# A three-stage decoder kernel on 8 cores: other order in the opening and at the two layer norms, eleven cross units split in one instruction each, one output split instead of whole

## The chip, the cores and the metric

The kernel runs on the 8 cores of one Trainium2 chip, one batch element on each core. Every core reads the same weights, so nothing is exchanged. The metric is device microseconds of the slowest core, the median of several runs; the profile is of one more execution.

## What is computed

For x and ctx of 128 x 512 (f32) per core, three blocks with a layer norm behind each residual:

```python
# 1. decayed linear attention, 32 heads of 128 (8 groups of 4 heads here)
q, k, v = silu(x @ qkv_w.T)                    # per head
y = ((q @ k.T) * decay_of_head) @ v
z = sigmoid(x @ gate_w.T) * norm_w * rmsnorm(y)
x = layernorm(x + z @ out_w.T)
# 2. cross attention to ctx: 32 query heads, 8 key/value heads, rotary positions, mask
q, k, v = rope(x @ Wq), rope(ctx @ Wk), ctx @ Wv
x = layernorm(x + softmax(mask(q @ k.T / sqrt(128))) @ v @ Wo)
# 3. gated feed-forward of width 1376, integer weights with scales
x = layernorm(x + scale * ((silu(x @ w_gate.T) * (x @ w_up.T)) @ w_down.T))
```

## The kernel before, in words

**Units.** All weights are cut into 69 units of 512 x 512 (1 MB each, a few smaller at the end), listed in the order of use by `_stream`: for each group g of four heads `q, k, v, gate` and the `out` of the group before; then `kx0, out7, vx0, vx1`; then for the cross heads `qx0..7`, `kx1` and, four places later, `outx0..7`; then three `f_gate`/`f_up` pairs and three `f_down`. SyncE loads them in that order into a ring of 8 slots (`load_unit`, L371); a slot is loaded again when TensorE has used it. Units 0 to 3 come in pieces.

**Split and whole.** A unit is 4 chunks of 128 x 512. Most are *split*: ScalarE rounds raw to a high part (`hi_of`, L415) and VectorE subtracts it to get the low part (`lo_of`, L661), each in two instructions of 128 x 1024 (the halves), and TensorE then does 12 matmuls in the reduced format (high x high, low x high, high x low; L999). Units in `WHOLE` (L111) skip ScalarE and VectorE and cost TensorE 8 full f32 matmul instructions. `q0, k0, out7, outx0, outx1, outx6, outx7, qx0, kx1` are whole.

**Order of the engines.** Each engine has its program written out by hand. `ahead(name, less)` on ScalarE and VectorE converts halves up to a place some units ahead of `name` (`hi_until`, `lo_until`), in the cross part `HI_PLAN` and `LO_PLAN` say up to where in step i. Since these stand in the one instruction stream of an engine, a half that has not landed holds up what is behind it: in group g ScalarE has the first half of the next group's `k` ahead of this group's gate (tanh, L512), and the first half of the next group's `v` ahead of the square of y (L441), from which VectorE makes z (L685) and TensorE turns it (L1052) ahead of the next `k` projection.

**Small loads.** Behind `q3` SyncE issues the positions (64 KB, one row read for all 128 partitions) and the table of angles (256 KB, rows of 2 KB), behind `q4` the mask and the scales, behind `q5` ctx (`ANGLES_GROUP, MASK_GROUP, CONTEXT_GROUP`, L54). norm_w (16 KB) is loaded behind unit 3, the constants (66 KB) behind unit 1.

**Ends.** The last output of the cross part (`outx7`) is accumulated into `acc` with the others; then VectorE adds acc to the residual (L917), takes the statistics (L721, L722), centres (L724), TensorE turns x in two parts (`turn_x`) between dummy matmuls that keep it busy (`keep_clock`, L1092), ScalarE and VectorE split the turned x (`x_hi_of`, `x_lo_of`), and `f_gate0` starts. Behind `f_down2` the same add, statistics and centring, a Newton step for the inverse, one scaling (L717) and one store (L396).

**The tail of the cross part.** Behind the exponentials of the last step ScalarE has the copy of y of step 6, three halves of the feed-forward units (`ahead(("outx", rest), 1)`), then the copy of the turned probabilities p_t (L436) which the last product with v needs, then two more halves, the copy of the last y, one more half. VectorE has `up_to(2 * FFN_START)` (nothing left to do there), normalises the last probabilities (L879) and does four halves.

Of the kernel before, what the change touches and what calls it, by code (L numbers as in the profile page):

```python
# [22 lines left out]
ALU = mybir.AluOpType  # L23
# [3 lines left out]
P = 128  # L27
# [26 lines left out]
ANGLES_GROUP, MASK_GROUP, CONTEXT_GROUP = 3, 4, 5  # L54
# [24 lines left out]
def _turns():  # L79
# [7 lines left out]
    for i in range(1, GROUPS + 2):  # L87
# [4 lines left out]
        if i == 4:  # L92
# [18 lines left out]
WHOLE = {UNIT[name] for name in (("q", 0), ("k", 0), ("out", GROUPS - 1), ("outx", 0), ("outx", 1), ("outx", 6),  # L111
                                   ("outx", GROUPS - 1), ("qx", 0), ("kx", 1))}
# [5 lines left out]
          2: [slice(0, 2), slice(2, 4)], 3: [slice(0, 2), slice(2, 4)]}  # L118

# [51 lines left out]
def build(nc, x_t, x_rows, ctx_t, pos, mask, weights, ffn_weights, ffn_scales, norm_w, decay, rope_table, consts, out):  # L171
# [62 lines left out]
    stats = sb("stats", [P, 6])  # L234
# [28 lines left out]
    y_ps = nc.alloc_psum_tensor("y_ps", [P, DIM], FP32)  # L263

# [41 lines left out]
    normed = sem("normed")  # L306
    angles_scaled = sem("angles_scaled")
# [48 lines left out]
    with nc.Block() as block:  # L356

        @block.sync
        def _(sp):
            def load_unit(n):  # L360
                ffn = n >= FFN_START
                source = ffn_weights if ffn else weights
                length = unit_shape(n)[1]
                at = n - FFN_START if ffn else n
                if n >= RING:
                    sp.wait_ge(unit_used, n - RING + 1)
                for j, rows in enumerate(PIECES.get(n, [slice(0, unit_shape(n)[0])])):
# [29 lines left out]
            sp.wait_ge(stored, 16)  # L397
# [7 lines left out]
        def _(act):  # L405
            def hi_of(n, h):

                if n not in COPIED:
                    return
                rows = halves(n)[h]  # L410
# [4 lines left out]
                nc.scalar.activation(dst, src, ACT.Copy).then_inc(hi_done, 1)  # L415
# [70 lines left out]
            for g in range(GROUPS):  # L486
# [19 lines left out]
                ahead(("gate", g))  # L506
# [7 lines left out]
                if g >= 1:  # L514
                    ahead(("out", g - 1))
# [128 lines left out]
        def _(dve):  # L644
# [8 lines left out]
            def lo_of(n, h):  # L653

                if n in WHOLE:
                    return
                dve.wait_ge(hi_done, 2 * COPIED.index(n) + h + 1)
                rows = halves(n)[h]
                src = slot_rows(raw, n, rows)
                src = src.bitcast(INT32) if n >= FFN_START else src  # L660
                nc.vector.tensor_tensor(slot_rows(w_lo, n, rows), src, slot_rows(w_hi, n, rows).bitcast(FP32),  # L661
                                        ALU.subtract).then_inc(lo_done, 1)
# [55 lines left out]

            def centre(n):

                link(nc.vector.bn_stats(stats[:, :], x_res[:, :]))  # L721
                nc.vector.bn_aggr(mean_var[:, :], stats[:, :]).then_inc(var_done, 1)  # L722
                dve.wait_ge(var_done, n + 1)
                nc.vector.tensor_scalar(x_res[:, :], x_res[:, :], mean_var[:, 0:1], None, ALU.subtract)\  # L724
                    .then_inc(centred, 1)
# [3 lines left out]
                dve.wait_ge(centred, n)  # L729
# [38 lines left out]
            for g in range(GROUPS):  # L768
                if g >= 1:
                    gate_y(g - 1)  # L770
                ahead(("q", g))
                if g >= 1:
                    scale_z(g - 1)
                ahead(("k", g))
                if g >= 1:
                    z_lo(g - 1)
                else:
                    dve.wait_ge(norm_w_in, 16)
                    link(nc.vector.tensor_scalar(nw[:, :], nw[:, :], 0.5, None, ALU.mult))
# [6 lines left out]
                ahead(("gate", g))  # L786
# [9 lines left out]
                if g >= 1:  # L796
                    ahead(("out", g - 1))
# [157 lines left out]
            for n in range(F_PARTS):  # L955
                ahead(("f_down", n))
            mid_lo_of(F_PARTS - 1)
            wait_used(dve, ("f_down", F_PARTS - 1))
            dve.wait_ge(normed, 2)
            link(nc.vector.scalar_tensor_tensor(out=x_res[:, :], in0=acc[:, :], scalar=scales[:, 2:3], in1=x_res[:, :],  # L960
                                                op0=ALU.mult, op1=ALU.add))
            centre(3)
            times_inv(x_res[:, :], x_res[:, :]).then_inc(normed, 1)

        @block.tensor
        def _(pe):
# [58 lines left out]

            def output(name, half=None):
# [11 lines left out]
                y_parts = (yx_full[g % len(yx_full)] if cross else y, hi[g % len(hi)], lo[g % len(lo)])  # L1038
                for h in (0, 1) if half is None else (half,):
                    wait_unit(n, h)  # L1040
                    last = products(acc[:, :], n, h, y_parts, g == 0 and h == 0, g == GROUPS - 1 and h == 1)
                if half != 0:
                    last.then_inc(unit_used, 1)
# [45 lines left out]
            def keep_clock(count, tensor, width=DIM):  # L1089

                for _ in range(count):
                    nc.tensor.matmul(y_ps[:, 0:width], tensor[:, 0:P], tensor[:, 0:width], start=True, stop=True)  # L1092
# [3 lines left out]
            keep_clock(4, squares, DIM // 2)  # L1096
# [3 lines left out]
            for g in range(GROUPS):  # L1100
                project(("q", g), x_parts)
                if g == 0:
                    pe.wait_ge(x_lo_done, 1)
                    pe.wait_ge(consts_in, 16)
                if g >= 1:
                    turn_z(g - 1)
                project(("k", g), x_parts)
                wait_out_of_bank(pe, ("q", g))
# [31 lines left out]
            def turn_x(n):  # L1140

                pe.wait_ge(centred, n)
                turn(("x_a", n), blocks(x_res)[0:2])
                turn(("x_b", n), blocks(x_res)[2:4])
# [74 lines left out]
            keep_clock(2, squares)  # L1219
            turn_x(2)  # L1220
            keep_clock(1, squares)
# [5 lines left out]
            def down(n):  # L1227
# [3 lines left out]
                parts, rows_of = (None, mid_hi[n], mid_lo[n]), lambda k: min(P, F_WIDTHS[n] - k * P)  # L1231
                for h in range(2):
                    wait_unit(unit, h)
                    last = products(acc[:, :], unit, h, parts, n == 0 and h == 0, n == F_PARTS - 1 and h == 1, rows_of)
# [108 lines left out]
```

## Time and profile before

| | |
|---|---|
| time, median of 3 runs | 279.28 us (277.76 to 279.48) |
| profiled execution: time | 279.38 us |
| its spans | core 0 277.6 us, the other seven 272.8 to 274.7 us |
| TensorE / VectorE / ScalarE busy (core 0) | 93% / 79% / 71% |
| DMA | 73.19 MB, mean 264 GB/s, the 16 engines over 90% busy in most slices of the first 155 us |

The time of an execution is that of its slowest core. Its span runs from the first to the last instruction; the 1.78 us between 277.60 and 279.38 lie around it. Busy TensorE is not TensorE at its peak: where it waits is read from the chain of waits. "proj" is the bank of a projection, "acc" that of an output, "w_hi" and "w_lo" are the two parts of a unit, "raw" is what the DMA lands.

### The profile page before, as it was taken

The page shows a single profiled execution, that of the slowest core. Times are in us where ns is not written, and L with a number is a line of the kernel's source. Part 1 is how long each engine was busy: PE and PEld are TensorE (multiplying, and loading weights), DVE is VectorE, ACT ScalarE, POOL GpSimd, SP SyncE. Part 2 cuts the span into 40 slices and gives each one's busy share as a digit, 9 for nine tenths or more (in the row PEclk, how much of TensorE's full clock was granted, in tenths as well). Part 3 has the DMA queues.
Part 4 walks back from the last instruction along what each step waited for, and adds up shares of the span by engine and source line. Part 5 has one row for each costly group of instructions (what it writes and reads, how often), then busy time and mean ns, then how long its engine had stood idle before and what let it go on. Part 6 is the DMA issues. An engine that isn't in the chain of part 4 may idle for free.

```text
span 277.6 us, 3455 instructions; the slowest of 8 cores (272.8 to 277.6 us)
## 1 busy us (share of the span) xinstructions
PE 257.3 (93%) x1206; PEld 196.9 (71%) x1206; DVE 218.0 (79%) x289; ACT 196.8 (71%) x339; POOL 0.4 (0%) x5
## 2 busy tenths in 40 slices
PE   5768699998899999999999999989999999999991
PEld 3337588887688888888888765757677777358980
DVE  2016699994988988889995787999899994679944
ACT  6746887875887968879896667477897446949630
POOL 0000000000000000000000000000000000000000
PEclk9999999999799999999999999999999999999998
DMA  6999999899999999999999869947476766373001
GB/s 67 313 299 319 346 342 347 286 265 340 337 332 342 344 354 353 321 328 341 341 352 326 299 182 386 334 166 302 152 214 243 254 240 218 109 297 113 2 0 38
DMA packets 12545, 73.19 MB, mean 264 GB/s; under 512 B 1648, under 2 KB 2032, under 8 KB 4592
## 3 DMA queue, kind: packets, MB, share of 16 engines
q1 hardware_dynamic: 12528, 72.97, 77.8%
q8 instruction: 10, 0.16, 0.3%
q14 instruction: 7, 0.06, 0.1%
HBM read 72.70 MB, written 0.26 MB: 263 GB/s over the span
## 4 chain that ended last, share of the span: by engine, by line
PE 71%; DMA 13%; ACT 5%; DVE 4%; SPq 3%; issue 2%; ACTq 0%
PE proj L999 39%; PE acc L999 17%; DMA raw<-weights 13%; PE turned_ps L1052 6%; ACT w_hi L415 3%; SPq L371 2%; PE y_ps L1172 2%; PE scores_ps L1157 2%; PE y_ps L1086 2%; PE scores_ps L1074 2%; ACT pb L570 1%; DVE w_lo L661 1%; DVE stats L721 1%; DVE z L685 1%; DVE neg_max L873 0%
## 5 line engine op out<-in xcount | busy, mean ns | idle before, releaser
L661 DVE TENSOR_TENSOR w_lo<-raw,w_hi 128x1024 fp32r<-128x1024 f32 (+2 forms) x120 | 138.8, 1201 | 20.0 <-ACT w_hi L415 19.8
L415 ACT ACTIVATE w_hi<-raw 128x1024 fp32r<-128x1024 f32 (+2 forms) x120 | 119.2, 1038 | 17.4 <-DMA raw<-weights 16.7
L999 PE MATMUL proj<-w_hi,x_hi 128*128 128x512 f32 (+1 forms) x172 | 73.7, 428 | 2.2 <-DVE w_lo L661 2.2
L999 PE MATMUL proj<-w_lo,x_hi 128*128 128x512 f32 (+1 forms) x172 | 67.3, 391 | 0.0
L999 PE MATMUL proj<-w_hi,x_lo 128*128 128x512 f32 (+1 forms) x172 | 53.1, 390 | 0.0
L999 PEld LDWEIGHTS proj<-w_hi,x_hi 128*128 128x128 f32 x172 | 32.8, 191 | 9.5 <-issue 2.6
L999 PEld LDWEIGHTS proj<-w_lo,x_hi 128*128 128x128 f32 x172 | 32.9, 191 | 6.8 <-issue 1.7
L999 PEld LDWEIGHTS proj<-w_hi,x_lo 128*128 128x128 f32 x172 | 32.5, 189 | 7.1
L570 ACT ACTIVATE pb<-pb,neg_max 128x128 f32<-128x128 f32 x32 | 12.5, 391 | 10.1 <-DVE neg_max L873 10.1
L999 PE MATMUL proj<-raw,x_raw 128*128 128x512 f32 x24 | 13.3, 704 | 4.1 <-DMA raw<-weights 3.1
L999 PE MATMUL acc<-raw,yx_full 128*128 128x512 f32 x32 | 14.6, 593 | 0.0
L999 PEld LDWEIGHTS proj<-raw,x_raw 128*128 128x128 f32 x24 | 5.2, 227 | 11.5 <-issue 11.0
L685 DVE SCALAR_TENSOR_TENSOR z<-gate,y_ps 128x512 f32<-128x512 f32 x8 | 5.5, 688 | 8.0 <-ACT squares L441 8.0
L999 PE MATMUL acc<-w_hi,y_hi 128*128 128x512 f32 x28 | 11.5, 412 | 0.0
L999 PE MATMUL acc<-w_lo,y_hi 128*128 128x512 f32 x28 | 10.9, 391 | 0.0
L1086 PE MATMUL y_ps<-v_sb,probs 128*128 128x128 f32 x64 | 8.5, 276 | 2.3 <-DVE probs L794 2.3
L1086 PEld LDWEIGHTS y_ps<-v_sb,probs 128*128 128x128 f32 x64 | 8.2, 191 | 2.9 <-DVE probs L794 2.5
L999 PEld LDWEIGHTS acc<-raw,yx_full 128*128 128x128 f32 x32 | 5.8, 190 | 5.7 <-issue 5.3
L1157 PEld LDWEIGHTS scores_ps<-kx_t,qx_t 128*128 128x128 f32 x64 | 8.3, 191 | 2.1 <-ACT qx_t L436 1.1
L441 ACT ACTIVATE squares<-y_ps 128x512 f32<-128x512 f32 x8 | 4.7, 592 | 7.0 <-PE y_ps L1086 7.0
L1157 PE MATMUL scores_ps<-kx_t,qx_t 128*128 128x128 f32 x64 | 8.5, 276 | 0.7 <-ACT qx_t L436 0.7
L1172 PE MATMUL y_ps<-p_t,vx 128*128 128x512 f32 x16 | 8.4, 605 | 0.6 <-ACT p_t L436 0.5
(136 smaller groups left out, 346.7 us busy)
## 6 DMA issues: line engine op xcount, KB each, us to landing
raw<-weights SPq DMA_DIRECT2D x56, 1024.0 KB, 10.6
raw<-ffn_weights SPq DMA_DIRECT2D x6, 1024.0 KB, 5.8
raw<-weights SPq DMA_DIRECT2D x8, 256.0 KB, 7.9
raw<-weights SPq DMA_DIRECT2D x4, 512.0 KB, 12.3
raw<-ffn_weights SPq DMA_DIRECT2D x2, 704.0 KB, 4.6
raw<-ffn_weights SPq DMA_DIRECT2D x1, 768.0 KB, 4.1
x_raw<-x_t SPq DMA_DIRECT2D x1, 256.0 KB, 2.9
table<-rope_table SPq DMA_DIRECT2D x1, 256.0 KB, 19.9
```

The costliest lines, as they stand in the source:

```text
L371: sp.dma_start(dst, src).then_inc(piece_in[n][j] if n in PIECES else raw_in[n % RING], 16)
L415: nc.scalar.activation(dst, src, ACT.Copy).then_inc(hi_done, 1)
L441: nc.scalar.activation(squares[:, :], y_ps[:, :], ACT.Square, accum_out=sq_sums[:, g:g + 1])\
L570: last = nc.scalar.activation(pb[i % 2][:, h, :], pb[i % 2][:, h, :], ACT.Exp, bias=neg_max[i % 2][:, h:h + 1], accum_out=row_sum[i % 2][: ...
L661: nc.vector.tensor_tensor(slot_rows(w_lo, n, rows), src, slot_rows(w_hi, n, rows).bitcast(FP32), ALU.subtract).then_inc(lo_done, 1)
L685: nc.vector.scalar_tensor_tensor(out=z[:, :], in0=gate[:, :], scalar=1.0, in1=y_ps[:, :], op0=ALU.add, op1=ALU.mult).then_inc(gated, 1)
L999: ins = nc.tensor.matmul(bank, left, right, start=(first and m == 0), stop=(last and m == len(high + low) - 1))
L1052: last = nc.tensor.transpose(turned_bank(name)[0:source.shape[-1], c, :], source, ident)
L1074: last = nc.tensor.matmul(scores_ps[:, h, :], k_t[:, h, :], q_t[:, h, :], start=True, stop=True)
L1086: last = nc.tensor.matmul(y_ps[:, cols], probs[:, h, :], v_sb[:, cols], start=True, stop=True)
L1157: last = nc.tensor.matmul(scores_ps[:, h, :], qx_t[:, h, :], kx_t[:, i, :], start=True, stop=True)
L1172: nc.tensor.matmul(y_ps[:, :], vx[:, i, :], p_t[:, :, :], start=True, stop=True).then_inc(y_done, 1)
```

## The change

In the opening, `v0` and `gate0` become whole, nine dummy matmuls stand ahead of `q0` in place of four, the wait for x_lo stands behind `k0`, norm_w is loaded behind `q1` and scaled in group 1, the conversions ahead in group 0 are shortened, and on VectorE the scores of group 0 come ahead of the low part of `q1`. Positions, table, mask, scales and ctx are loaded two groups later.

Eleven cross units (`qx2..7`, `outx2..6`) get their high part in one ScalarE instruction and their low part in one VectorE instruction of 128 x 2048. `outx6` is split and no longer whole.

At both ends the last unit (`outx7`, `f_down2`) is computed in two column halves into two other banks; acc with the units before it is added to the residual while the last unit runs; each column half is added and gets its statistics by itself; centring (and the last scaling and the store) go by column halves. The dummies behind `outx7` write the bank of `f_gate0`; the one behind `turn_x(2)` is gone. On ScalarE the three halves ahead of p_t are gone, the two halves of `f_gate0` stand behind it.

```diff
-ANGLES_GROUP, MASK_GROUP, CONTEXT_GROUP = 3, 4, 5
+ANGLES_GROUP, MASK_GROUP, CONTEXT_GROUP = 5, 6, 7
-WHOLE = {... ("q", 0), ("k", 0), ("out", GROUPS - 1), ("outx", 0), ("outx", 1), ("outx", 6), ...
+WHOLE = {... ("q", 0), ("k", 0), ("v", 0), ("gate", 0), ("out", GROUPS - 1), ("outx", 0), ("outx", 1), ...
+MERGED = {UNIT[name] for name in (*[("qx", i) for i in range(2, GROUPS)], *[("outx", i) for i in range(2, 7)])}
+COLUMN_HALVES = [slice(0, DIM // 2), slice(DIM // 2, DIM)]
...
# SyncE
-            load_unit(2)
-            load_unit(3)
-            sp.dma_start(nw[:, :], norm_w).then_inc(norm_w_in, 16)
-            for n in range(4, len(UNITS)):
+            for n in range(2, len(UNITS)):
                 load_unit(n)
                 kind, g = UNITS[n]
+                if (kind, g) == ("q", 1):
+                    sp.dma_start(nw[:, :], norm_w).then_inc(norm_w_in, 16)
...
-            sp.wait_ge(normed, 3)
-            sp.dma_start(out, x_res[:, :]).then_inc(stored, 16)
+            for c, cols in enumerate(COLUMN_HALVES):
+                sp.wait_ge(normed, 3 + c)
+                sp.dma_start(out[:, cols], x_res[:, cols]).then_inc(stored, 16)
...
# ScalarE, hi_of (lo_of on VectorE likewise)
+                if n in MERGED and h == 1:
+                    return
+                rows = slice(0, unit_shape(n)[0]) if n in MERGED else halves(n)[h]
...
-                ahead(("gate", g))
+                ahead(("gate", g), 2 if g == 0 else 0)
...
-            ahead(("outx", rest), 1)
             probs_turned(last_g)
-            ahead(("outx", rest + 1), 1)
+            up_to(2 * (FFN_START + 1))
             yx_hi_of(last_g)
...
# VectorE
+            def add_sides(last_unit, add):
+                link(add(x_res[:, :], acc[:, :]))
+                for side, cols in enumerate(COLUMN_HALVES):
...
+                    add(x_res[:, cols], sides[side]).then_inc(side_read, 1)
+                    dve.wait_ge(side_read, 2 * (last_unit[0] == "f_down") + side + 1)
+                    last = statistics(side, cols)
...
-            wait_used(dve, ("outx", last_g))
+            wait_used(dve, ("outx", last_g - 1))
             dve.wait_ge(normed, 1)
-            link(nc.vector.tensor_tensor(x_res[:, :], acc[:, :], x_res[:, :], ALU.add))
+            add_sides(("outx", last_g), lambda dst, src: nc.vector.tensor_tensor(dst, src, dst, ALU.add))
             centre(2)
...
-                ahead(("gate", g))
+                if g >= 1:
+                    ahead(("gate", g))
...
-                if g >= 1:
-                    ahead(("out", g - 1))
+                ahead(("out", g - 1) if g >= 1 else ("gate", g))
...
# TensorE
+            def by_columns(n, operand, rows_of=lambda k: P):
...
+                for side, cols in zip(sides, COLUMN_HALVES):
...
-            keep_clock(4, squares, DIM // 2)
+            keep_clock(9, squares, width=DIM // 2)
...
-            keep_clock(2, squares)
+            pe.wait_ge(bank_free(("f_gate", 0)), JOB["f_gate", 0] // PROJ_BANKS)
+            keep_clock(2, squares, bank_of(("f_gate", 0)))
             turn_x(2)
-            keep_clock(1, squares)
```

## Rows read from the trace of the kernel before

**Rows 1.** Spans and mean granted TensorE clock of two cores.
```profile
core 0: 277.6 us, clock 0.990
...
core 2: 274.1 us, clock 0.990
```
**Rows 2.** Chain of waits of core 0: start us, us, what.
```profile
48.12 20.17 DMA raw<-weights
...
71.71 4.03 PE proj L999 x12
```
**Rows 3.** Chain of waits of core 2.
```profile
23.06 23.65 DMA raw<-weights
...
52.27 2.75 PE proj L999 x12
...
69.11 2.76 PE proj L999 x12
```
**Rows 4.** Timeline of core 0, TensorE: z of group 1 turned, ahead of k2.
```profile
51.56 0.60 PE L1052 MATMUL turned_ps<-cst,z 128*128 128x128 f32 x4
```
**Rows 5.** Windows 53 to 57 us, core 0, then core 2; last columns DMA share, GB/s.
```profile
53.00:57.00 4.00, 4.00 (x21) 3.31 (x20) 3.48 (x5) 3.84 (x7) 0.00 (x0) 1.00 0.75 206
...
53.00:57.00 4.00, 4.00 (x21) 3.30 (x20) 4.00 (x5) 3.99 (x7) 0.00 (x0) 1.00 1.01 356
```
**Rows 6.** Timeline of core 0, opening: k0; landings of v0, gate0, q1; then q1.
```profile
14.99 3.67 PE L999 MATMUL proj<-raw,x_raw 128*128 128x512 f32 x8 [0.73 <-issue]
...
18.25 1.06 ACT L415 ACTIVATE w_hi<-raw 128x1024 fp32r<-128x1024 f32 x1 [3.35 <-DMA raw<-weights]
...
22.88 1.06 ACT L415 ACTIVATE w_hi<-raw 128x1024 fp32r<-128x1024 f32 x1 [0.81 <-DMA raw<-weights]
...
26.84 2.01 ACT L415 ACTIVATE w_hi<-raw 128x1024 fp32r<-128x1024 f32 x2 [1.94 <-DMA raw<-weights]
...
30.21 0.68 DVE L794 TENSOR_TENSOR probs<-scores_ps,decay_sb 128x512 f32<-128x512 f32 x1
...
31.86 0.48 PE L999 MATMUL proj<-w_hi,x_hi 128*128 128x512 f32 x1
```
**Rows 7.** Groups by line and shape, VectorE: busy us, mean ns of one | idle before.
```profile
L661 DVE TENSOR_TENSOR w_lo<-raw,w_hi 128x1024 fp32r<-128x1024 f32 x102 | 119.9, 1217 | 19.5 <-ACT w_hi L415 19.2
...
L661 DVE TENSOR_TENSOR w_lo<-raw,w_hi 128x704 fp32r<-128x704 int32 x4 | 3.4, 883 | 0.0
...
L735 DVE TENSOR_TENSOR x_lo<-turned_ps,x_hi 128x256 fp32r<-128x256 f32 x4 | 1.5, 418 | 1.8 <-ACT x_hi L469 1.8
```
**Rows 8.** Timeline of core 0, cross part: four halves back to back on each engine.
```profile
204.22 3.88 ACT L415 ACTIVATE w_hi<-raw 128x1024 fp32r<-128x1024 f32 x4
...
208.26 4.62 DVE L661 TENSOR_TENSOR w_lo<-raw,w_hi 128x1024 fp32r<-128x1024 f32 x4
```
**Rows 9.** Chain of waits of core 0, from the last cross step to the feed-forward part.
```profile
231.81 0.70 DVE neg_max L873
...
237.50 0.49 ACT p_t L436
...
239.16 5.16 PE acc L999 x12
244.35 0.70 DVE x_res L917
...
248.08 10.90 PE proj L999 x48
...
259.41 3.85 PE proj L999 x24
```
**Rows 10.** Chain of waits of core 0, the last norm.
```profile
271.62 0.76 DVE x_res L960
...
273.76 0.16 DVE var_eps L726
...
274.58 0.55 DVE x_res L717
```

More of the change, by code:

```diff
@@ L656, in lo_of @@
                     return
-                dve.wait_ge(hi_done, 2 * COPIED.index(n) + h + 1)
-                rows = halves(n)[h]
+                if n in MERGED and h == 1:
+                    return
+                dve.wait_ge(hi_done, 2 * COPIED.index(n) + (2 if n in MERGED else h + 1))
+                rows = slice(0, unit_shape(n)[0]) if n in MERGED else halves(n)[h]
                 src = slot_rows(raw, n, rows)
@@ L717, in times_inv, with statistics @@
                 return nc.vector.tensor_scalar(dst, src, inv[:, :], newton[:, :], ALU.mult, ALU.mult)
-            def centre(n):
-                link(nc.vector.bn_stats(stats[:, :], x_res[:, :]))
-                nc.vector.bn_aggr(mean_var[:, :], stats[:, :]).then_inc(var_done, 1)
+            def statistics(part, cols):
+                return nc.vector.bn_stats(stats[:, part, :], x_res[:, cols])
+            def add_sides(last_unit, add):
+                link(add(x_res[:, :], acc[:, :]))
+                for side, cols in enumerate(COLUMN_HALVES):
+                    if side == 0:
+                        dve.wait_ge(first_side_done, 1 if last_unit[0] == "outx" else 2)
+                    else:
+                        wait_used(dve, last_unit)
+                    add(x_res[:, cols], sides[side]).then_inc(side_read, 1)
+                    dve.wait_ge(side_read, 2 * (last_unit[0] == "f_down") + side + 1)
+                    last = statistics(side, cols)
+                    if side == 0:
+                        last.then_inc(half_stats, 1)
+                    else:
+                        link(last)
+                dve.wait_ge(half_stats, 1 if last_unit[0] == "outx" else 2)
+            def centre(n):
+                if n == 1:
+                    link(nc.vector.bn_stats(stats[:, 0, :], x_res[:, :]))
+                    nc.vector.bn_aggr(mean_var[:, :], stats[:, 0, :]).then_inc(var_done, 1)
+                else:
+                    nc.vector.bn_aggr(mean_var[:, :], stats[:, :, :]).then_inc(var_done, 1)
                 dve.wait_ge(var_done, n + 1)
-                nc.vector.tensor_scalar(x_res[:, :], x_res[:, :], mean_var[:, 0:1], None, ALU.subtract)\
-                    .then_inc(centred, 1)
+                for cols in COLUMN_PARTS[n]:
+                    nc.vector.tensor_scalar(x_res[:, cols], x_res[:, cols], mean_var[:, 0:1], None, ALU.subtract)\
+                        .then_inc(centred, 1)
                 link(nc.vector.tensor_scalar(var_eps[:, :], mean_var[:, 1:2], LN_EPS, None, ALU.add))
@@ L728, in centre @@
                 newton_step(var_eps[:, :])
-                dve.wait_ge(centred, n)
+                dve.wait_ge(centred, sum(len(COLUMN_PARTS[m]) for m in range(1, n + 1)))
             def x_lo_of(n):
@@ L1024, in project @@
                     last.then_inc(unit_used, 1)
+            def by_columns(n, operand, rows_of=lambda k: P):
+                x, xh, xl = operand
+                count = unit_shape(n)[0]
+                for side, cols in zip(sides, COLUMN_HALVES):
+                    pairs = []
+                    for h in (0, 1):
+                        rows = halves(n)[h]
+                        high, low = [], []
+                        for k in range(rows.start, rows.stop):
+                            some = slice(0, rows_of(k))
+                            whole = w_cast if n >= FFN_START else raw
+                            hi, lo, full = (slot_rows(t, n, rows)[some, k - rows.start, cols]
+                                            for t in (w_hi, w_lo, whole))
+                            if n in WHOLE:
+                                high.append((h, x[some, k, :], full))
+                            else:
+                                high += [(h, xh[some, k, :], hi), (h, xh[some, k, :], lo)]
+                                low.append((h, xl[some, k, :], hi))
+                        pairs += high + low
+                    waited = -1
+                    for m, (h, left, right) in enumerate(pairs):
+                        if h > waited:
+                            wait_unit(n, h)
+                            waited = h
+                        last = nc.tensor.matmul(side, left, right, start=(m == 0), stop=(m == len(pairs) - 1))
+                    if cols is COLUMN_HALVES[0]:
+                        last.then_inc(first_side_done, 1)
+                last.then_inc(unit_used, 1)
             def output(name, half=None):
@@ L1038, in output @@
                 y_parts = (yx_full[g % len(yx_full)] if cross else y, hi[g % len(hi)], lo[g % len(lo)])
+                if cross and g == GROUPS - 1:
+                    pe.wait_ge(scores_capped, GROUPS)
+                    by_columns(n, y_parts)
+                    return
                 for h in (0, 1) if half is None else (half,):
                     wait_unit(n, h)
-                    last = products(acc[:, :], n, h, y_parts, g == 0 and h == 0, g == GROUPS - 1 and h == 1)
+                    last = products(acc[:, :], n, h, y_parts, g == 0 and h == 0,
+                                    g == GROUPS - (2 if cross else 1) and h == 1)
                 if half != 0:
@@ L1140, in turn_x @@
             def turn_x(n):
-                pe.wait_ge(centred, n)
-                turn(("x_a", n), blocks(x_res)[0:2])
-                turn(("x_b", n), blocks(x_res)[2:4])
+                for part in (0, 1):
+                    pe.wait_ge(centred, 2 * n - 1 + part)
+                    turn((("x_a", "x_b")[part], n), blocks(x_res)[2 * part:2 * part + 2])
             turn_x(1)
@@ L1231, in down @@
                 parts, rows_of = (None, mid_hi[n], mid_lo[n]), lambda k: min(P, F_WIDTHS[n] - k * P)
+                if n == F_PARTS - 1:
+                    pe.wait_ge(side_read, 2)
+                    by_columns(unit, parts, rows_of)
+                    return
                 for h in range(2):
                     wait_unit(unit, h)
-                    last = products(acc[:, :], unit, h, parts, n == 0 and h == 0, n == F_PARTS - 1 and h == 1, rows_of)
+                    last = products(acc[:, :], unit, h, parts, n == 0 and h == 0, n == F_PARTS - 2 and h == 1, rows_of)
                 last.then_inc(unit_used, 1)
```

47 lines of the change are left out of this document (27 added, 20 removed).

## The prediction

> **What bounds the kernel now.** I read the spans of the cores first, then the chain of waits of the slowest core, and then looked with the timeline and the windows at the places where that chain leaves TensorE. The reader is to see three things. First, one core sets the time: core 0 takes 277.6 us, core 2 274.1 [rows 1], and core 0 loses its 3.5 us in one place. Its chain runs through a DMA that lands at 48.12 + 20.17 = 68.29 us, and k3, the projection behind that, starts at 71.71 [rows 2]. Second, where no landing is late TensorE sets the pace: on core 2 the k projections of two groups start at 52.27 and 69.11, 16.84 us apart [rows 3]. On core 0 z of group 1 is turned by 51.56 + 0.60 = 52.16 [rows 4], so k3 was due at 69.00; it came 2.71 later, after a wait, and then took 4.03 in place of 2.75 us, part of it at the lower clock: together 3.99 us. Third, at both norms TensorE waits for a string of short VectorE instructions: its last output ends at 239.16 + 5.16 = 244.32 and the feed-forward part starts at 248.08 [rows 9].
>
> **The change part by part.** All sums go against the profiled execution: 277.60 span and 1.78 around it are 279.38, 0.1 above the median of 279.28.
>
> *Opening.* v0's first half lands at 18.25, gate0's second at 22.88, q1 at 26.84 [rows 6]. k0 ends at 14.99 + 3.67 = 18.66 already, so the five more dummies, which can only bring q0 and k0 forward, save at most 0.4 us ahead of v0; I take 0. As whole units v0 and gate0 need no ScalarE or VectorE: gate0 ends at 22.88 + 3.67/2 = 24.7, its scores, probabilities and y (0.9 + 0.7 + 0.9 us) at 27.2. VectorE now has probabilities 0 ahead of q1's low part; before they came behind it, at 30.21, and q1 could start only at 31.86. Now q1 starts one high half and one low half (1.06 + 1.22) behind its landing, at 29.1: about 2.8 us earlier. Most of it does not last. The projection of k2 waits for z of group 1, this for the square, and that stands on ScalarE behind the first halves of k2 and v2. On core 2 the chain runs through the landing of k2 at 23.06 + 23.65 = 46.71 to k2's start at 52.27 [rows 3], and the bytes ahead of it are the same; there the opening gains 0. On core 0 v2's half was in ScalarE's hands 0.2 us before it held up z: gain 0.2. The bounds are 0 and 2.8; I take 0 for core 2 and 0.2 for core 0, where the rows put them.
>
> *Positions and table moved.* The late DMA on core 0 (v3) lies in the queue behind q3, the positions, the table and k3. While the two small loads ran, its engines were busy 0.75 of the time and moved 206 GB/s; core 2, with the same loads, had 1.01 and 356 [rows 5]. Behind q5 they meet a stream that has run ahead for two groups more: five units at some 3.1 us each land in 15.6 us, TensorE takes 16.84 for them, so the lead grows by some 1.2 us a group. What comes behind is not late then, by an estimate of 0 to 1 us in the worst case; angles, mask and ctx are used late in the first part or in the second, so nothing waits for the loads themselves. ctx's low part now comes in group 7 just ahead of kx0 and may hold it for 0.1 us, in front of a longer wait for z. Gain on core 0 between 0 and 3.99; I take 3.99, since the low share of the engines lies exactly where the small packets lie. Core 0 comes to 277.60 - 0.2 - 3.99 = 273.4, and core 2 with 274.1 is now the slowest.
>
> A rule speaks against so large a gain. The Trainium skill, DMA: Bandwidth & Descriptors, section Bandwidth, has 0.95 us for a transfer of 64 KB; by it I estimate 2 us for both loads together, half of what k3 lost. By that the other half of the dip is not theirs and stays, and the time would be 275.3. It is the first rival below.
>
> *Merged units.* Halves back to back come every (4.62 - 1.217)/3 = 1.134 us on VectorE [rows 7, 8], so a pair takes 2.35. The time of one grows by (1217 - 883)/320 = 1.04 ns an element [rows 7]; one of 2048 is then 1.217 + 1024 x 1.04 = 2.29: 0.06 less per unit, 0.7 us over eleven. On ScalarE four in 3.88 us leave still less. TensorE's use of these units lies 1 us (qx2) to some 6 us behind their low part, so waiting for whole units costs nothing. If that cover were gone, a first half would come 1.13 us later. I take 0; the bounds are -0.7 and +1.
>
> *outx6 split and the tail of the cross part.* TensorE gains 3.43 - 2.75 = 0.7; VectorE gets 2.29 us of low part behind the row maximum, which ends at 232.5 [rows 9]. It held free time there up to 234.2, so the last normalisation ends at 235.45, 0.35 later than before. y of step 6 has its low part by 236.1, outx6's first half runs 236.1 to 237.5. p_t, which waited behind three halves and came at 237.50, is ready at 236.6, so the product with v follows at once: to 238.4, outx6's second half to 239.7, outx7 to 243.2 against 244.32. Columns of 256 cost their share: with 352 columns 24 matmuls take 3.85, 0.160 us each [rows 9], with 512 0.229.
>
> *First end.* Before, 3.76 us lay between outx7 and f_gate0. Now the whole add is done early, and behind outx7 stand an add of 256 columns (0.42 [rows 7]), statistics (0.42), aggregate (0.2) and half a centring (0.35): 1.5 us with the gaps. VectorE comes late to it, though: the second half of f_up0 reaches ScalarE at 241, VectorE ends it at 242.25, then whole add, first side and its statistics to 243.9. So x is centred at 245.3, turned and split at 246.1, and f_gate0 starts there, no dummy being in between: 2.0 us earlier. Both tail parts together: 2.0, bounds 1.0 (VectorE some steps later) and 2.7 (not late).
>
> *Last end.* From the end of f_down2 to the var_eps behind the centring were 273.76 - 271.62 = 2.14 us [rows 10]; now 0.5 + 0.47 + 0.22 + 0.54 = 1.75. The scaling by halves ends at 0.73 in place of 0.55 behind its start, the second store is smaller. Gain 0.3, bounds 0 and 0.6.
>
> Sum: 274.1 - 2.0 - 0.3 = 271.8, and 1.78 around it: **273.5 us**, 2.1% below 279.28.
>
> **Rivals.** *The loads cost only their bytes.* For: core 2 had them at 356 GB/s. Against: the chains of cores 3 and 4 (no rows shown) run through the landing of v3 behind these loads as well. 320 KB at 356 GB/s are 0.92 us; core 0 keeps 3.07 of its 3.99: 277.6 - 0.2 - 0.9 - 2.3 + 1.78 = 276.0.
> *The ends pay nothing.* VectorE with outx6's low part and the two adds is the last in each step: 274.1 + 1.78 = 275.9. Against: TensorE's waits there are VectorE strings that get shorter whatever comes ahead of them.
> *The clock.* TensorE now waits some 2 us ahead of v0 and of q1; k3 shows what a fall of the clock costs, 1.3 us. Two such falls that last: 276.1. For: on core 0 it fell after a wait of 2 us. Against: groups 1 and 2 wait for landings anyway and hide it.
> *Slower.* In two cross steps VectorE has 8.9 us of work where TensorE has 8.2, and four of the merged units lie there. If an instruction of 2048 elements took 4.6 us, half the rate, 4 x 2.3 + 7 x 1.3 = 18 us would be added: 291. It decides from some 1.2 us more per unit, where the 6 us of gain are used up. Against: 704 and 1024 lie on one line [rows 7].
>
> **How the numbers follow.** Forecast 0.66 (273.5; its own range 271.5 to 275.3), loads cost their bytes 0.14 (276.0), ends pay nothing 0.10 (275.9), clock 0.06 (276.1), slower 0.04. About 1%, 2.8 us, is what a measurement of this kernel can tell from no change: faster is below 276.5. Half to two thirds of the rivals at 276 fall below that: faster 0.83, same 0.13, slower 0.04. The range goes from 271.0 (opening and ends at their better bounds) to 277.0 (the whole stall of k3 kept).
>
> **What would show it.** Right: k3 follows k2 by 16.84 us on every core, and no core ends over 1 us behind the others; q1 starts near 29 us and k2 still near 52; one low part of 2.29 us in the cross part; f_gate0 some 2.4 to 3 us behind outx7 in place of 3.76; the last var_eps 1.75 us behind f_down2. Wrong: a chain that runs through a landing behind q3 or q5, a merged instruction over 2.4 us, TensorE waiting for VectorE's low parts in the cross steps, f_gate0 late by the halves of f_up0. The forecast fails as a whole if a core still loses 3 us to its DMA.

## The result, and the profile after

The changed kernel takes 291.4 us (291.3 to 292.9), the kernel before 279.28: slower by 12.1 us on the medians, and by a ratio of 1.048 [1.042, 1.054] on means. The forecast was 273.5. The profiled execution took 291.3 us. Of 68 executions of the kernel before that were timed beside the experiments, 4 show cores at a lowered mean clock (0.81 to 0.90), and the ratios of the experiments leave such executions out, but of the changed kernel there is none without it.

The spans of the cores after come first, as in [rows 1].

```profile
core 0: 289.5 us, clock 0.895
core 1: 287.3 us, clock 0.895
core 2: 272.2 us, clock 0.995
core 3: 273.2 us, clock 0.995
core 4: 289.0 us, clock 0.895
core 5: 289.0 us, clock 0.893
core 6: 272.0 us, clock 0.993
core 7: 271.9 us, clock 0.995
```

Four cores end where the forecast had the slowest one (271.8), four end 15 to 18 us behind, with a mean clock 0.10 lower. The page of core 0 shows when, in its slices of 7.2 us:

```profile
PEclk9988888888888888888888889999999999999999
```

The windows of core 0 give the level (the columns are busy time by engine, then the granted clock, DMA share and GB/s):

```profile
9.00:12.00 3.00, 3.00 (x8) 1.31 (x8) 0.00 (x0) 2.98 (x12) 0.00 (x0) 1.00 0.99 337
14.00:18.00 4.00, 3.03 (x9) 1.29 (x8) 0.00 (x0) 1.12 (x2) 0.00 (x0) 0.81 0.94 289
...
160.00:172.00 12.00, 12.00 (x56) 10.16 (x55) 6.40 (x13) 6.87 (x11) 0.00 (x0) 0.81 0.83 268
173.00:185.00 12.00, 11.70 (x43) 7.23 (x43) 9.08 (x19) 7.56 (x13) 0.00 (x0) 1.00 0.75 228
```

The clock is full while q0 runs, 0.81 from 13.2 us on, and full again from 172.7 us, with TensorE nearly as busy behind that point as ahead of it (11.70 and 12.00 of 12 us). The four cores fall at 12.7 to 13.4 us and rise 159.6 to 159.8 us later. It is always a pair of neighbours: cores 0 and 1 and cores 4 and 5 here. A chip has four such pairs, and by the mean clocks of the six executions 19 of the 24 fell, twice all four of an execution. What the level costs stands in the chain of core 0, where the projections k1, k2 and k3 are:

```profile
34.38 3.15 PE proj L1040 x12
...
54.11 3.15 PE proj L1040 x12
...
73.59 3.15 PE proj L1040 x12
```

Twelve matmuls take 3.15 us in place of 2.75, and a group 19.48 (73.59 - 54.11) in place of 16.84 [rows 3]. Core 2, next to it, was spared, and its chain answers [rows 3] and [rows 10]:

```profile
52.33 2.77 PE proj L1040 x12
...
69.20 2.76 PE proj L1040 x12
...
137.14 12.05 DMA raw<-weights
...
149.22 1.06 ACT w_hi L430
150.28 0.53 ACT ctx_hi L545
...
150.83 0.70 DVE ctx_lo L842
...
151.57 1.66 PE proj L1040 x6
...
242.77 11.14 PE proj L1040 x48
...
265.54 1.09 PE y_ps L1092 x9
...
268.28 0.16 DVE var_eps L766
```

k2 starts at 52.33 (52.27 before), k3 follows by 16.87, and f_down2 ends at 265.54 + 1.09 = 266.63 and the last var_eps starts 1.65 us behind it, as forecast (1.75). The middle of it was not forecast: kx0 at 151.57 waits for ctx, and ctx for the landing of a weight. The timeline of core 2's TensorE has the end of outx7 and the start of f_gate0:

```profile
237.80 1.89 PE L1092 MATMUL y_ps<-raw,yx_full 128*128 128x256 f32 x8
...
242.77 0.47 PE L1040 MATMUL proj<-w_hi,x_hi 128*128 128x512 f32 x1 [0.26 <-issue]
```

f_gate0 starts 242.77 - 239.69 = 3.08 us behind outx7 (forecast 2.9, before 3.76 [rows 9]). The start flatters: the 48 matmuls take 11.14 us for 10.90 [rows 9], so 0.4 of the 0.7 us is left at their end. The merged units, grouped by shape as in [rows 7], came as forecast too, 2.28 us for 2.29:

```profile
L677 DVE TENSOR_TENSOR w_lo<-raw,w_hi 128x1024 fp32r<-128x1024 f32 x78 | 91.8, 1218 | 2.5 <-ACT w_hi L430 2.5
...
L677 DVE TENSOR_TENSOR w_lo<-raw,w_hi 128x2048 fp32r<-128x2048 f32 x11 | 24.9, 2282 | 0.0
```

So two questions: what takes the clock, and where the gain would have gone without that.

### The profile page after: what moved, and what is told of

Its sections match the earlier page's. It is cut to its first block, busy times and chain, and to the rows that moved or that the text cites. A ratio compares the mean times of both kernels' runs of the same rounds, so it can differ in the third digit from the quotient of the medians.

```text
span 289.5 us, 3514 instructions; the slowest of 8 cores (271.9 to 289.5 us)
## 1 busy us (share of the span) xinstructions
PE 277.2 (96%) x1227; PEld 217.0 (75%) x1227; DVE 218.6 (76%) x286; ACT 192.7 (67%) x326; POOL 0.4 (0%) x5
## 4 chain that ended last, share of the span: by engine, by line
PE 85%; DVE 4%; DMA 4%; issue 2%; SPq 2%; ACT 2%; DVEq 0%; ACTq 0%
PE proj L1040 50%; PE acc L1040 16%; PE turned_ps L1129 8%; DMA raw<-weights 4%; PE y_ps L1163 3%; PE scores_ps L1151 3%; PE scores_ps L1235 3%; PE y_ps L1250 2%; SPq L384 1%; DVE w_lo L677 1%; ACT w_hi L430 1%; ACT pb L585 1%; DVE x_res L957 1%; DVE stats L736 0%; PE y_ps L1092 0%
## 5 line engine op out<-in xcount | busy, mean ns | idle before, releaser
L677 DVE TENSOR_TENSOR w_lo<-raw,w_hi 128x1024 fp32r<-128x1024 f32 (+4 forms) x107 | 135.7, 1310 | 4.3 <-ACT w_hi L430 4.2
L430 ACT ACTIVATE w_hi<-raw 128x1024 fp32r<-128x1024 f32 (+4 forms) x107 | 114.6, 1124 | 6.7 <-DMA raw<-weights 6.0
L1040 PEld LDWEIGHTS proj<-w_hi,x_hi 128*128 128x128 f32 x164 | 34.4, 210 | 6.9 <-issue 1.9
L825 DVE COPY k_t<-turned_ps 128x512 f32<-128x512 f32 x8 | 5.5, 691 | 24.6 <-PE turned_ps L1129 24.6
L1040 PE MATMUL proj<-raw,x_raw 128*128 128x512 f32 x40 | 20.2, 657 | 2.7 <-DMA raw<-weights 2.4
L1040 PEld LDWEIGHTS proj<-raw,x_raw 128*128 128x128 f32 x40 | 7.9, 206 | 12.2 <-issue 9.1
L835 DVE TENSOR_TENSOR probs<-scores_ps,decay_sb 128x512 f32<-128x512 f32 x8 | 5.5, 690 | 11.7 <-PE scores_ps L1151 11.6
L1040 PE MATMUL acc<-w_lo,y_hi 128*128 128x512 f32 x28 | 12.1, 433 | 0.0
L1151 PEld LDWEIGHTS scores_ps<-q_t,k_t 128*128 128x128 f32 x64 | 9.8, 222 | 1.6 <-issue 0.6
L447 ACT ACTIVATE v_sb<-proj 128x512 f32<-128x512 f32 x8 | 4.8, 596 | 9.2 <-PE proj L1040 9.2
L1151 PE MATMUL scores_ps<-q_t,k_t 128*128 128x128 f32 x64 | 10.0, 309 | 0.0
```

The costliest lines, as they stand in the source:

```text
L430: nc.scalar.activation(dst, src, ACT.Copy).then_inc(hi_done, 2 if n in MERGED else 1)
L825: nc.vector.tensor_copy(k_t[:, :, :], turned_bank(("k", g))[:, :, :]).then_inc(turned_free(("k", g)), 1)
L835: nc.vector.tensor_tensor(probs[:, :, :], scores_ps[:, :, :], decay_sb[:, g * GROUP:(g + 1) * GROUP, :], ALU.mult).then_inc(scores_out, 1)
L1040: ins = nc.tensor.matmul(bank, left, right, start=(first and m == 0), stop=(last and m == len(high + low) - 1))
L1151: last = nc.tensor.matmul(scores_ps[:, h, :], k_t[:, h, :], q_t[:, h, :], start=True, stop=True)
```

## Experiments: what takes the clock

What differs most from before ahead of 13 us is the number of dummies (nine, all on zeros) and that v0 and gate0 are whole units. In the changed kernel the dummies end at 1.46 + 6.12 = 7.58 us, and q0 and k0 follow 1.23 us later, when their first piece has landed; these are rows of core 0's TensorE:

```profile
1.46 6.12 PE L1169 MATMUL y_ps<-squares 128*128 128x256 f32 x18 [1.46 <-DVE squares L780]
8.81 7.69 PE L1040 MATMUL proj<-raw,x_raw 128*128 128x512 f32 x16 [1.23 <-DMA raw<-weights]
```

**Four dummies** in the changed kernel, all else kept:

```diff
-            keep_clock(9, squares, width=DIM // 2)
+            keep_clock(4, squares, width=DIM // 2)
```

> The changed kernel with four dummy matmuls ahead of q0 in place of nine, nothing else. In the changed kernel some cores have a granted clock of 0.81 from 13 to 173 us and end at 287 to 289 us, the others at 272 to 273. Theory W (the nine dummies bring TensorE to full clock ahead of q0 on all cores at once, and the full f32 matmuls of q0 and k0 then start at full clock together; that takes the clock away): no stretch at 0.81, all cores 272 to 274, time 273 to 276 us. Rival U (four whole units in a row do it, whatever stands ahead of them): 0.81 stays on at least two cores, 288 to 293 us.

Measured: 277.47 us, ratio 0.995 [0.993, 0.997], no core at 0.81 in the profile and no lowered mean in any of ten executions. With four dummies q0 runs at half clock at first, at four matmuls in 3 us where the changed kernel does eight (window of core 2). The count of matmuls is the surer sign here: cores 0, 1, 3, 4 and 7 print 1.00 in this window and do four matmuls all the same.

```profile
9.00:12.00 3.00, 2.90 (x4) 1.38 (x5) 0.00 (x0) 2.98 (x11) 0.00 (x0) 0.50 1.04 360
```

**v0 and gate0 split again**, nine dummies kept:

```diff
-WHOLE = {... ("q", 0), ("k", 0), ("v", 0), ("gate", 0), ("out", GROUPS - 1), ...
+WHOLE = {... ("q", 0), ("k", 0), ("out", GROUPS - 1), ...
```

> The changed kernel with v0 and gate0 split as before, the nine dummies and all else kept. Theory W: 0.81 stays on at least two cores, 288 to 293 us. Rival U: no 0.81; q1 again starts some 3 us later, k2 by the landings at the same place, so 273 to 277 us.

Measured: 293.02 us, six cores at 0.81 in the profile, and at least one pair down in each of six executions. The whole units are not the cause.

**The kernel before with nine dummies**, and nothing else of the change:

```diff
-            keep_clock(4, squares, DIM // 2)
+            keep_clock(9, squares, DIM // 2)
```

> The kernel before with nine dummies in place of four, nothing else. Theory W: the dummies alone take the clock: 0.81 on at least two cores and 280 + 15 = 293 to 299 us. Rival U: no 0.81, 277 to 280 us as before. If one of the two causes alone is not enough (the dummies and the whole units together are needed), this and the two runs beside it all show no 0.81.

Measured: 294.96 us, cores 2 and 3 at 0.81 from 13.5 us on, and at least one pair down in each of six executions. The nine dummies alone are enough.

**Six dummies** in the changed kernel:

```diff
-            keep_clock(9, squares, width=DIM // 2)
+            keep_clock(6, squares, width=DIM // 2)
```

> The changed kernel with six dummies instead of nine. Theory T (what counts is whether TensorE is at full clock when q0 starts): on the cores where the granted clock is 1.00 ahead of q0 the fall to 0.81 comes about 1 us behind q0 and lasts some 160 us, and the time is 288 to 293 us. Theory D (each core that starts q0 at full clock adds to it, and only many at once bring the fall): with six dummies only some cores are at full clock then, no core shows 0.81, 276 to 278 us.

Measured: 277.61 us, no core at 0.81 in the profile; two of ten executions had it on one pair. In the profile four cores run q0 at full clock and four at half (cores 4 and 5, from 9 to 12 us):

```profile
9.00:12.00 3.00, 3.00 (x4) 1.28 (x5) 0.00 (x0) 2.87 (x9) 0.00 (x0) 0.50 1.06 361
...
9.00:12.00 3.00, 3.00 (x8) 1.32 (x7) 0.00 (x0) 2.84 (x9) 0.00 (x0) 1.00 1.07 388
```

So a core that starts q0 at full clock isn't lost by that; theory D fits better than T, but two of ten executions fell and no run varies the number of cores by itself, so D is not shown.

**Nine dummies, and q0 waits** until k0 has landed:

```diff
             pe.wait_ge(x_in, 16)
+            pe.wait_ge(piece_in[1][KC - 1], 16)
```

> The changed kernel, nine dummies, but q0 waits until all of k0 has landed (some 14.5 us in place of 8.8), so that the clock which the dummies raised has fallen again when the first real product starts. Theory X (q0 starting at full clock on many cores): no 0.81, 277 to 281 us with the later opening. Theory Z (the nine dummies by themselves): 0.81 from 13 to 14 us on as before, 290 to 296 us.

Measured: 277.80 us, no 0.81 in the profile. One of ten executions, without a trace, took 313.7 us, with all four cores of one die at a mean clock of 0.81 to 0.83. In the other nine the same nine dummies do no harm when the clock has fallen again ahead of q0 (core 2: 0.50 at 15 to 18 us). Theory Z falls.

**q0 and k0 on zeros**, then **k0 alone** and **q0 alone**, each with nine dummies:

```diff
+            zeros = squares[:, :].rearrange("p (k c) -> p k c", c=P)
+            first_parts = (zeros, zeros, zeros)
...
-                project(("q", g), x_parts)
+                project(("q", g), x_parts if g else first_parts)
...
-                project(("k", g), x_parts)
+                project(("k", g), x_parts if g else first_parts)
```

> The changed kernel, nine dummies, with q0 and k0 projected from a tile of zeros in place of x (so group 0 is left out of the result); TensorE does the same instructions in the same time. Theory X (it is the real operands of q0 and k0, run at full clock on many cores at once, that bring the fall): no stretch at 0.81 from 13 us on, 276.5 to 279 us. Theory Y (the early full clock, or the instructions whatever they multiply): 0.81 from some 13 us on, on at least one pair of cores in nearly every execution, 288 to 293 us.

> The changed kernel, nine dummies, q0 real, k0 alone projected from zeros (group 0's k is left out of the result). If q0 at full clock on all cores brings the fall: 0.81 from some 13 us on at least a pair of cores, 288 to 293 us. If it needs k0, or both: no 0.81, 276.5 to 279 us.

> The changed kernel, nine dummies, k0 real, q0 alone projected from zeros (group 0's q is left out of the result). If q0 brings the fall: no 0.81, 276.5 to 279 us. If any first unit with real operands at full clock does: 0.81 some 4 us later than in the changed kernel, at 16 to 18 us, 288 to 293 us.

Here zeros stand in place of x, and the weights are as before. Measured: both on zeros 277.75 us, no core at 0.81 and no lowered mean in ten executions; k0 alone 291.86 us, six cores at 0.81, at least one pair down in each of four; q0 alone 277.33 us, none in the profile, but one of nine executions, without a trace, took 307.73 us, with one die at means of 0.81 to 0.85. The windows of core 2 with k0 on zeros, then with q0 on zeros:

```profile
9.00:12.00 3.00, 3.00 (x8) 1.33 (x7) 0.00 (x0) 2.98 (x11) 0.00 (x0) 1.00 1.04 355
14.00:18.00 4.00, 2.71 (x9) 1.06 (x7) 0.00 (x0) 1.12 (x2) 0.00 (x0) 0.81 0.93 278
```

```profile
9.00:12.00 3.00, 3.00 (x9) 1.34 (x8) 0.00 (x0) 2.98 (x11) 0.00 (x0) 1.00 1.03 395
14.00:18.00 4.00, 4.00 (x13) 1.91 (x12) 0.00 (x0) 1.08 (x2) 0.00 (x0) 1.00 1.03 307
```

TensorE does the same eight or nine matmuls in 9 to 12 us at the same clock; only the values differ. What brings the fall is q0 with its real operands at full clock. In all 22 executions of the four kernels whose profiles have this on every core (the changed one, the two with nine dummies above, k0 on zeros) at least one pair is down. With q0 on zeros, k0, v0 and what follows run at full clock with real operands, and the profile has no 0.81. That it takes all eight cores together is an argument from the six dummies, not shown. Nor are nine dummies the only way in: three of the 68 executions of the kernel before, and two more with four dummies below, have pairs at a mean of 0.88 to 0.90, without a trace.

## Experiments: where the forecast gain went

With four dummies the change was to give 273.5 and gives 277.5. For the sizes below I take the time at which TensorE gives back each unit, from the profiled execution, as mean and largest value over the eight cores. From k2 to k3: before 17.8 and 20.8 us, with four dummies 16.9 and 16.9, so the stall at k3 is gone on every core. But from k6 to k7: before 16.9 and 16.9, now 17.8 and 20.0, and from out6 to kx0: before 4.4 and 4.4, now 5.4 and 7.9. The chain of core 1 with four dummies shows both places:

```profile
109.35 18.26 DMA raw<-weights
127.63 1.07 ACT w_hi L430
128.72 1.02 DVE w_lo L677
...
129.87 1.22 DVE w_lo L677
131.09 0.61 DVE probs L835
...
132.90 2.76 PE proj L1040 x12
135.68 15.48 DMA raw<-weights
151.18 0.45 ACT w_hi L430
...
152.15 0.62 ACT ctx_hi L545
152.79 0.70 DVE ctx_lo L842
...
153.54 2.49 PE proj L1040 x6
```

k7 lands at 127.6 behind ctx in the queue, its low part holds up the probabilities of group 6 on VectorE, and q7 waits 1.05 us for the y of these; k7 then waits another 1.58 us for z of group 6, which VectorE makes behind two more low parts and the mask's arithmetic. Then ctx's high part stands on ScalarE behind a half of vx1 that lands at 151.2, and kx0 waits for ctx.

**The old opening** (four dummies, v0 and gate0 split, the old order on all engines), with the loads moved, the merged units and both ends:

```diff
-            keep_clock(9, squares, width=DIM // 2)
+            keep_clock(4, squares, width=DIM // 2)
...
-                ahead(("gate", g), 2 if g == 0 else 0)
+                ahead(("gate", g))
...
-                    ahead(("out", g - 1), 1 if g < GROUPS - 1 else 0)
+                    ahead(("out", g - 1))
```

> The changed kernel with the opening as before (four dummies, v0 and gate0 split, norm_w behind unit 3, old order on ScalarE, VectorE and TensorE); kept are the positions and table two groups later, the merged units, outx6 split and both ends. Both theories: no 0.81. If the prediction's sums for these parts hold (the stall of k3 gone, 2.0 us at the first end and its tail, 0.3 at the last), 273.5 us within 1.5, 2% under before; if the loads cost only their bytes, 276.

Measured: 277.65 us, 0.995 [0.992, 0.997]. k2 is given back at 54.8 us on the mean (before 54.6, new opening with four dummies 54.2): the new opening is worth some 0.5 us there at most, though k1 comes 2.3 earlier (35.5 for 37.8), and that is no more than a hint, since the cores of one execution differ by 4 us and more at k2 (52.0 to 56.5 with four dummies). And k7 and kx0 stand as well (up to 21.1 and 6.1), so it isn't the earlier opening that makes them late.

**The loads back** behind q3, q4 and q5, with the new opening and four dummies; then the same **with the old opening**:

```diff
-ANGLES_GROUP, MASK_GROUP, CONTEXT_GROUP = 5, 6, 7
+ANGLES_GROUP, MASK_GROUP, CONTEXT_GROUP = 3, 4, 5
```

> The changed kernel with four dummies, and the loads of positions, table, mask and ctx back behind q3, q4 and q5. Theory M (the stall only moved: these loads cost the weight stream some 8 us of lead wherever they stand ahead of kx0): on cores where v2 lands late, k3 comes up to 4 us late again, and in exchange k7 follows k6 by 16.9 us and kx0 follows out6 by 4.4 us on every core; 276 to 278 us, no better and no worse by 1 us than with the loads moved (277.5). Theory N (the forecast's: behind q5 the loads are hidden, and what stalls in group 7 is another thing): the stalls of group 7 stay and those of k3 come on top, 279 to 281 us.

> The kernel before with the merged units, the split of outx6, its tail and both ends alone: opening and places of the loads are those of before. The ends pay what the cores of the changed kernel show from k7 on, 2.0 us: the slowest core, which loses 4 us at k3, ends at 275.6 in place of 277.6, and the time is 277.0 to 277.6 (ratio 0.993). If the ends pay nothing: 279.3 us.

Measured: 276.63 us, 0.994 [0.991, 0.996], against 277.47 with the loads moved; every core has 16.9 from k6 to k7 and 4.4 or 4.5 to kx0 again, and k3 and k4 stand by at most 1.1 and 1.5 us. Theory M: moved, the loads gain nothing. The ends alone, with the old opening, gave 276.16 and 276.50 in the two executions at full clock (the other two, at 295.8 us, had one and two pairs at a mean of 0.89, so there is no ratio), a little better than expected, since k3 stood 1.5 us at most in the profiled one.

**Mask and residual behind vx1**, ctx behind q6; then also **positions and table behind q4**; then these **with the lookup kept in group 5**:

```diff
-                if (kind, g) == ("q", MASK_GROUP):
+                if (kind, g) == ("vx", 1):
+                    sp.dma_start(x_res[:, :], x_rows).then_inc(res_in, 16)
                     sp.dma_start(mask_i[:, :], mask).then_inc(mask_in, 16)
...
-ANGLES_GROUP, MASK_GROUP, CONTEXT_GROUP = 5, 6, 7
+ANGLES_GROUP, CONTEXT_GROUP = 5, 6
# second: ANGLES_GROUP, CONTEXT_GROUP = 4, 6
# third: 5, 6, and
-                if (kind, g) == ("q", ANGLES_GROUP):
+                if (kind, g) == ("q", ANGLES_GROUP - 1):
```

> Four dummies; positions and table behind q5, ctx behind q6 instead of q7, and mask, scales and the residual x behind vx1, so that they are ahead of nothing that group 7 needs (the mask's arithmetic moves to VectorE's wait ahead of the residual). Theory M: the stream has 17 us in hand behind vx1 and loses nothing there, k7 follows k6 by 16.9 us and kx0 follows out6 by 4.4 on every core, the slowest core ends at 271.5 to 273 and the time is 273.3 to 275, what was forecast for the change. Theory N: the stalls of group 7 stay, 277 to 278 us.

> As the run with mask and residual behind vx1, but positions and table behind q4 in place of q5 (ctx behind q6). Theory M, with its budget: the stream gains some 1.2 us of lead a group, positions and table cost 4, ctx 2, and TensorE stands when a k unit has landed less than some 9 us before its use is over; with a group more between the two loads neither is late: k4 to k7 each follow by 16.9 (17.8 in the group of the angles), the slowest core ends at 272 to 274, 274 to 275.8 us. If the order of the loads makes no difference: 276.0 us, with stalls of 1 to 2 us at k5 or k7 on two cores of eight.

> As the run before it with positions and table behind q4, but their arithmetic and the lookup on TensorE stay in group 5, as in the changed kernel; ctx behind q6, mask and residual behind vx1, four dummies. Theory A (what stood at k5 was the lookup, which waited for ScalarE and VectorE behind a late weight, not the lead of the stream): k5 follows k4 by 16.9 us, k6 follows k5 by 17.8, k7 by 16.9, kx0 follows out6 by 4.4 on every core; the slowest core ends at 271.5 to 273.5, 273.3 to 275.2 us. Theory L (the lead is used up behind q4 whatever is looked up there): k5 stays 1 to 2 us late on about half of the cores, 275.5 to 276 us.

Measured: 275.98 us (0.990 [0.983, 0.996]), 275.69 (0.987 [0.983, 0.990]) and 275.97 (0.987 [0.983, 0.991]). kx0 stands no more (4.4 to 4.9 us in all three), which fits ctx's place as what held it; mask and residual moved in the same runs, so ctx alone is not shown. But the stall only moves on: in the first to k6 and k7, mainly on two cores (up to 19.1 us), in the second to k5 on four (up to 19.6 where 17.8 is due), in the third to k5 on three (up to 18.5 for 16.9). In the second, on core 2, what stood was the lookup, whose arithmetic VectorE does behind the low part of a late weight:

```profile
73.43 19.25 DMA raw<-weights
...
95.70 1.23 DVE w_lo L676
...
98.28 0.29 DVE onehot L796
...
98.62 1.16 PE proj L1198 x8
```

Moved out of there, 0.4 us of stall stay at k5 on the mean for 0.7, and the time is the same: A and L both hold in part. These three kernels, 1.0 to 1.3% faster than the kernel before, lie within 0.3 us of each other.

**No merged unit**, with four dummies:

```diff
-MERGED = {UNIT[name] for name in (*[("qx", i) for i in range(2, GROUPS)], *[("outx", i) for i in range(2, 7)])}
+MERGED = set()
```

> The changed kernel with four dummies, no merged unit. In the kernel before outx3 ended 53.8 us behind qx0 on each core, in the changed one 53.4. If the merged units are worth those 0.4 us, 53.8 comes back; if they are worth nothing, as forecast, it stays at 53.4.

Measured: outx3 ends 53.8 us behind qx0 on every core of the one execution, as before, so merging is worth 0.4 us.

## Why the prediction was wrong

*The step that failed* is the opening's "five more dummies, which can only bring q0 and k0 forward, save at most 0.4 us ahead of v0; I take 0". That they save nothing was right (277.33 and 277.75 us with nine dummies and q0 on zeros, 277.47 with four), and the "can only" wrong: they also raise the clock on all eight cores ahead of q0, and with q0's real operands that costs some pairs of cores 160 us at 0.81. The nine dummies alone bring the loss (294.96), and taking five away takes it off (277.47). The clock was a rival, but as a fall to half clock behind a wait of TensorE, at 1.3 us each, seen core by core; it had 0.06 and 276.1. What came is the reverse, a fall without a wait, behind the densest start. None of the eight spans of before showed such a level, and no step asked what all cores do at the same moment. The range (to 277.0) did not hold it, and the rival on the slower side, the 2048-element instructions, was the wrong mechanism at the right time (291 by luck): they took 2.28 us.

The Trainium skill, TensorE: Matmul & The Clock Gate, Part 1, section "Seeing it yourself", names this third level, 13/16 of the full clock, as a limit on peak current that depends on the data and that zeros don't trip. The trace agrees on the level (0.81) and on the data (277.75 with zeros in place of x in q0 and k0). It differs where the page lets the limit take a whole die while the load lasts: here it took pairs of cores, left two cores of the same die at full clock, and ended after 160 us with TensorE nearly as busy; and the kernel before, with its cores as busy, ran at 1.00 [rows 5]. Three executions without a trace (311.6 us of the kernel before, and the 313.7 and 307.73 above) have all four cores of one die down, at means of 0.81 to 0.90, which is nearer to the page; what set them off is not known. By the page's rule every core of either kernel would be at 0.81, the kernel before too, whose 279.28 us show that it was not.

*A second step failed*, under the first: "What comes behind is not late then, by an estimate of 0 to 1 us in the worst case." It was 3.1 us at k7 and 3.5 at kx0 on core 1, 0.9 and 1.0 on the mean. The price of the loads was read too low. Core 2's window with 356 GB/s [rows 5] was taken as a core that pays nothing but the bytes (0.92 us), yet on that core k3 lands 5.55 us behind q3, and on the mean of the eight cores 5.74, where 3.24 is the gap when the two loads are elsewhere (four dummies). Behind q5 they make the gap to k5 5.82, and behind q4 that to k4 5.78: some 2.5 us of the stream's lead on the mean, up to 4.5 on one core, wherever they stand. The lead was worked out as a gain of 1.2 us a group, which two groups hardly make up, and not what is needed of it: ScalarE and VectorE make units ready far ahead in a fixed order, with the step's own short work behind them. And ctx's work in group 7 "may hold it for 0.1 us"; it held kx0 by all that the half ahead of it was late. So 3.99 us of gain for the loads was the right reading of core 0's stall (gone on every core) and wrong as a gain in time (276.63 with the loads back).

*A third term was too low:* 274.1 took core 2 for the slowest once core 0's stall is gone. Core 2 gives back k2 at 55.0 us, but the cores of one execution spread there, and the latest is at 56.0 before and at 56.0 to 57.7 in the runs above. In the last of the three late-load runs core 4, with a span of 274.4 in place of 271.8, has 1.7 us from k2 (56.7) and 0.8 from k7.

Two sums are off as well. 271.8 and 1.78 are 273.6, not 273.5. The time worked out from the Trainium skill's price, with half of core 0's dip kept, comes to 277.6 - 0.2 - 2.0 - 2.3 + 1.78 = 274.9, not 275.3.

*Right in mechanism, with the size measured:* the opening lost by k2 (with four dummies k1 2.2 us earlier than before, k2 0.4 on the mean, within the spread of the cores; forecast 0 to 0.2); the merged units 0.4 (forecast 0, bound 0.7); the tail and the first end 0.8 + 0.4 = 1.2, where 2.0 were forecast (outx3 to outx7 18.2 to 17.4, on to the end of f_gate0 6.5 to 6.1); the last end 0.4 (forecast 0.3; from f_down2 to the span's end 6.0 to 5.6). Merged units, tail and ends are 2.0 together, on all cores, against 2.3.

*What stays open:* why q0 at full clock brings the fall and k0 and v0, as dense and with real operands, do not; why only some of the pairs fall; what sets its 160 us; and what the executions of a whole die at a lowered clock are. Only when q0 starts and what it multiplies were varied, and how many cores take part only through the six dummies.

## What to carry to other kernels

A warm-up that costs nothing on one core is a change for the whole chip: ask what all cores do in the same microsecond, and look at the granted clock of every core, not of the slowest, ahead of any other reading. When a stall is moved by moving a load, count what the new place queues in front of (here q7's ctx in front of k7, and ctx's own work behind a late half), since a stream with little lead gives the time back at the next place. A gain that rests on one core's stall in one execution is worth no more than the distance to the next slowest core.

## What was not expected of the hardware

A third level of the clock, 0.81, on pairs of cores, for 159.6 to 159.8 us from its start (158.9 to 160.3 in the three other profiles that have it), with full clock behind it and TensorE nearly as busy. It needs data: the same matmuls of q0 with zeros in place of x, at the same clock and in the same microseconds, left it out of the profile. A projection of twelve matmuls took 3.15 us for 2.75 there, 15% more at a clock 19% lower.
